# Routing in pieces under the shared expert of a mixture-of-experts layer

## The diff under test

The shared steps are unrolled, and VectorE's routing is cut into pieces, one behind each step's own work: picks in steps 1 to 4, places in 5, the tile table in 6, one-hot matrices of three token tiles a step from step 7, the list in step 13, the shares in 14. TensorE's products for the routing follow in the same steps. The shared expert reads xn2 in SBUF. Its result goes from PSUM by ScalarE into yo, and GpSimd adds it to X. h takes one PSUM buffer (half of pC) instead of two; the other half of pC serves the routing. The one-hot matrices of a token tile are built by two operations instead of eight, in six buffers instead of two; ScalarE multiplies the token numbers in.

```diff
+HB = 6
-        in_tile = a2("in_tile", [P, 2, TOPK, P], F16)
-        tok_of = a2("tok_of", [P, 2, TOPK, RT], F16)
+        tok_of = a2("tok_of", [P, HB, TOPK, RT], F16)
+        in_tile = Arena(nc, a3.at)("in_tile", [P, HB, TOPK, P], F16)
...
+        FIRST_HOT, HOTS, GATHER_AT = 7, 3, 13
+        def hots(u):
+            first = HOTS * (u - FIRST_HOT)
+            return range(max(0, min(first, NT)), max(0, min(first + HOTS, NT)))
...   GpSimd
+            def add_shared(u):
+                pool.wait_ge(y_e, done(u))
+                pool.tensor_tensor(X[:, u, :], X[:, u, :], yo[:, u % 2], ALU.add).then_inc(y_added, 1)
+            for u in range(GATHER_AT):
+                add_shared(u)
             pool.wait_ge(shared_stored, 16)
             pool.wait_ge(rowtok_ready, 1)
-            for n in range(SHARED_T, ETILES):
+            gather_tile(SHARED_T)
+            add_shared(GATHER_AT)
+            gu_split(SHARED_T)
+            for u in range(GATHER_AT + 1, 2 * SHARED_T):
+                add_shared(u)
+            for n in range(SHARED_T + 1, ETILES):
                 gather_tile(n)
                 gu_split(n)
...   ScalarE
-            def y_keep(i, k):
+            def y_keep(i, k, stored):
                 act.wait_ge(dn_e, done(u, 3))
...
+                else:
+                    act.wait_ge(y_added, done(u - 2))
                 act.activation(yo[:, q], pD[:, q], ACT.Copy).then_inc(y_e, 1)
+            def tokens_of(t):
+                act.wait_ge(hot_ready, t + 1)
+                if t >= HB:
+                    act.wait_ge(hot_used, t - HB + 1)
+                act.activation(flat(tok_of[:, t % HB]), flat(tok_of[:, t % HB]), ACT.Copy, scale=tokid[:, t:t + 1]).then_inc(tok_ready, 1)
...   VectorE
-                for k in range(TOPK):
-                    dve.tensor_scalar(in_tile[:, t % 2, k], iotap[:, :], slot_lo[:, k, t:t + 1], None, ALU.is_equal)
-                    ins = dve.tensor_scalar(tok_of[:, t % 2, k], iotap[:, 0:RT], slot_hi[:, k, t:t + 1], tokid[:, t:t + 1],
-                                            ALU.is_equal, ALU.mult)
+            def hot(t):
+                if t >= HB:
+                    dve.wait_ge(hot_used, t - HB + 1)
+                dve.tensor_tensor(in_tile[:, t % HB], iotap[:, :].unsqueeze(1).to_broadcast([P, TOPK, P]),
+                                  bc(slot_lo[:, :, t], [P, TOPK, P]), ALU.is_equal)
+                dve.tensor_tensor(tok_of[:, t % HB], iotap[:, 0:RT].unsqueeze(1).to_broadcast([P, TOPK, RT]),
+                                  bc(slot_hi[:, :, t], [P, TOPK, RT]), ALU.is_equal).then_inc(hot_ready, 1)
...
-            for i, k, looped in shared_steps(dve):
-                step(i, k, looped, routed=False)
-                add_shared(i, k - 1)
+            for i, k, looped in flat_steps():
+                u = 4 * i + k
+                step(i, k, looped, routed=i == S_LOOPS)
+                if u == 1:
+                    biased()
+                if u <= TOPK:
+                    pick(u - 1)
+                if u == TOPK:
+                    chosen()
+                if u == TOPK + 1:
+                    places()
+                    halves_of_slots()
+                if u == TOPK + 2:
+                    tile_table()
+                for t in hots(u):
+                    hot(t)
+                if u == GATHER_AT:
+                    rows_of_tokens()
+                if u == GATHER_AT + 1:
+                    shares()
...   TensorE
+                rows = xr[:, wp, q] if routed else xn2[:, u]
-                pe.wait_ge(h_lo_e, done(u - 2))
+                pe.wait_ge(h_lo_e, done(u - 1))
-                    ins = pe.transpose(pC[0:FH, q, c * P:(c + 1) * P], hh[:, q, c * FH:(c + 1) * FH], ident[:, :])
+                    ins = pe.transpose(pC[0:FH, 0, c * P:(c + 1) * P], hh[:, q, c * FH:(c + 1) * FH], ident[:, :])
+            pe.wait_ge(sc_ready, 1)
             x_turn(0, 0)
...
+            for i, k, looped in flat_steps():
+                u = 4 * i + k
+                step(i, k, looped, next_routed=u + 1 >= 2 * SHARED_T)
+                if u == TOPK:
+                    places()
+                for t in hots(u - 1):
+                    rows_of(t)
```

More of the change, by code:

```diff
@@ L314, in build @@
         etab_ready, shared_stored = sem("etab_ready"), sem("shared_stored")
-        hot_ready, hot_used, rowtok_ready = sem("hot_ready"), sem("hot_used"), sem("rowtok_ready")
+        hot_ready, tok_ready, hot_used, rowtok_ready = sem("hot_ready"), sem("tok_ready"), sem("hot_used"), sem("rowtok_ready")
         ew_loaded = [sem(f"ew_loaded{p}") for p in range(2)]
-        xr_loaded = [sem(f"xr_loaded{p}") for p in range(2)]
         row_gathered = [[sem(f"row_gathered{p}{q}") for q in range(2)] for p in range(2)]
@@ L384, in build, with flat_steps @@
         S_LOOPS = 2 * SHARED_T // 4 - 1
[L386 to L394, removed]
+        def flat_steps():
+            for u in range(1, 4 * S_LOOPS + 5):
+                yield (u - 1) // 4, (u - 1) % 4 + 1, True
         def routed_steps(eng):
@@ L491, in _ @@
             sp.dma_start(eb[:, :], e_bias.rearrange("(o f) -> o f", o=1).to_broadcast([P, NE])).then_inc(rout_loaded, 16)
[L493 to L500, removed]
             def load_weights(i, m, e=None):
@@ L524, in _ @@
             sp.wait_ge(shared_stored, 16)
[L525 to L530, removed]
             sp.wait_ge(etab_ready, 1)
@@ L587, in _ @@
         def _(pool):
-            for s in (gw_lo, dw_lo, fw_lo, fh_lo_ready):
+            for s in (gw_lo, dw_lo, fw_lo, fh_lo_ready, y_added):
                 pool.sem_inc(s, 2)
@@ L765, in _ @@
         def _(act):
-            act.sem_inc(y_e, 2 + 2 * SHARED_T)
+            act.sem_inc(y_e, 2)
             for s in (gw_hi, dw_hi, x_hi_e, sg_e, h_hi_e,
@@ L895, in h_split @@
                 act.wait_ge(dn_e, done(u - 2, 3))
-                act.activation(flat(h_hi[:, q]), pC[0:FH, q, 0:2 * P], ACT.Copy).then_inc(h_hi_e, 1)
-            def y_keep(i, k):
+                act.activation(flat(h_hi[:, q]), pC[0:FH, 0, 0:2 * P], ACT.Copy).then_inc(h_hi_e, 1)
+            def y_keep(i, k, stored):
                 u, q = 4 * i + k, k % 2
                 act.wait_ge(dn_e, done(u, 3))
-                act.wait_ge(ys_written[q], 16 * (2 * i + k // 2 + 1 - SHARED_T))
-                act.activation(yo[:, q], pD[:, q], ACT.Copy).then_inc(y_e, 1)
+                if stored:
+                    act.wait_ge(y_added, done(2 * SHARED_T - 1))
+                    act.wait_ge(ys_written[q], 16 * (2 * i + k // 2 + 1 - SHARED_T))
+                else:
+                    act.wait_ge(y_added, done(u - 2))
+                act.activation(yo[:, q], pD[:, q], ACT.Copy).then_inc(y_e, 1)
+            def tokens_of(t):
[3 more added lines that the diff above has]
+                act.activation(flat(tok_of[:, t % HB]), flat(tok_of[:, t % HB]), ACT.Copy, scale=tokid[:, t:t + 1]).then_inc(tok_ready, 1)
             def step(i, k, looped, routed, stored):
@@ L907, in step @@
                     x_split(i, k + 1)
+                if not stored:
+                    for t in hots(4 * i + k - 1):
+                        tokens_of(t)
                 if routed and k % 2 == 1 and (looped or 2 * i + (k + 1) // 2 < ETILES) and not kept(i, (k + 1) // 2):
@@ L912, in step @@
                 silu(i, k)
-                if stored:
-                    y_keep(i, k - 1)
+                y_keep(i, k - 1, stored)
             act.wait_ge(sc_done, NT)
@@ L926, in _ @@
             silu(0, 0)
[L927 to L930, removed]
+            for i, k, looped in flat_steps():
+                step(i, k, looped, routed=i == S_LOOPS, stored=False)
             for i, k, looped in routed_steps(act):
@@ L933, in _ @@
             h_split(0, HALVES - 1)
-            y_keep(0, HALVES - 1)
+            y_keep(0, HALVES - 1, True)
             stage_end(act, 3)
@@ L1013, in _ @@
         def _(dve):
-            for s in (y_added, x_lo_e, hh_e, h_lo_e, o_added, fh_ready):
+            for s in (x_lo_e, hh_e, h_lo_e, o_added, fh_ready):
                 dve.sem_inc(s, 2)
@@ L1186, in _, with biased, pick @@
                 norm_r(g)
[L1187 to L1190, removed]
             iot = iotam[:, :].unsqueeze(1).to_broadcast([P, NT, NE])
-            for k in range(TOPK):
+            def biased():
+                dve.wait_ge(rout_loaded, 32)
+                dve.wait_ge(consts_ready, 3)
+                dve.wait_ge(sc_ready, 1)
+                steps(dve.tensor_tensor(sw[:, :, :], sc[:, :, :], eb[:, :].unsqueeze(1).to_broadcast([P, NT, NE]), ALU.add))
+            def pick(k):
                 steps(dve.tensor_reduce(mx[:, :], sw[:, :, :], AX.X, ALU.max))
@@ L1198, in _ @@
                 steps(dve.tensor_tensor(oh[:, k], iot, bc(ix[:, :], [P, NT, NE]), ALU.is_equal))
-                steps(dve.scalar_tensor_tensor(out=flat(sw[:, :, :]), in0=flat(oh[:, k]), scalar=NEG, in1=flat(sw[:, :, :]),
```

(115 more changed lines are left out.)

## What the kernel has to compute

```python
x = hidden_states.reshape(-1, 512)                       # 2048 tokens, after layernorm
scores = sigmoid(x @ router_w.T)                         # 2048 x 16
_, topk_idx = top_k(scores + e_bias[None, :], 4)
topk_w = take_along_axis(scores, topk_idx, axis=1)
topk_w = topk_w / (topk_w.sum(axis=-1, keepdims=True) + 1e-20)
routed = sum over experts of combine * (silu(x @ g.T) * (x @ u.T)) @ d.T     # inner width 192
shared = silu(x @ shared_gate_w.T) * (x @ shared_up_w.T) @ shared_down_w.T
x = x + routed + shared
```

## Baseline

| what | value |
|---|---|
| median of three runs | 1528.84 us |
| profiled execution, its own time | 1526.11 us |
| its span in the profile | 1524.4 us |
| TensorE busy | 1264.2 us, 83% of the span |
| VectorE busy | 745.1 us, 49% |
| ScalarE busy | 569.9 us, 37% |
| GpSimd busy | 659.4 us, 43% |
| chain that ended last | TensorE 67%, VectorE 13%, DMA 9% |

### Profiler output for the unedited kernel

One profiled execution on the slowest core, in us unless ns is written; L12 is line 12 of the kernel. 1 busy time (PEld: TensorE's weight loads), 2 busy tenths in 40 slices (PEclk: granted clock), 3 DMA queues, 4 the chain that ended last, 5 costly groups with the idle time before them and its releaser, 6 DMA issues.

```text
span 1524.4 us, 21979 instructions
## 1 busy us (share of the span) xinstructions
PE 1264.2 (83%) x7439; PEld 1072.0 (70%) x7439; DVE 745.1 (49%) x1286; ACT 569.9 (37%) x978; POOL 659.4 (43%) x400
## 2 busy tenths in 40 slices
PE   6456619059999999999991767799999999999998
PEld 2245519039888998898881555688888888888886
DVE  5359994874544454444444899642222222222222
ACT  1456612113566666666662333422212111211211
POOL 0089921300576776766755783313233231321311
PEclk9779965559999999999996788899999999999999
DMA  6188422102588888888885562301010010100002
GB/s 233 48 237 252 143 63 78 61 14 89 169 255 261 263 268 256 258 262 258 253 262 193 172 200 62 124 0 42 1 42 29 13 41 0 41 0 0 0 28 83
DMA packets 82418, 192.68 MB, mean 126 GB/s; under 512 B 10976, under 2 KB 27360, under 8 KB 82368
## 3 DMA queue, kind: packets, MB, share of 16 engines
q1 hardware_dynamic: 69728, 150.60, 30.7%
q0 software_dynamic: 12640, 41.43, 9.0%
HBM read 158.44 MB, written 33.55 MB: 126 GB/s over the span
## 4 chain that ended last, share of the span: by engine, by line
PE 67%; DVE 13%; DMA 9%; issue 4%; ACT 3%; POOL 3%; SPq 1%; DVEq 0%; ACTq 0%; POOLq 0%
PE pB L1459 8%; PE pB L1460 8%; PE pB L1461 8%; DMA Ys<-yo 6%; PE pA L1459 4%; PE pA L1460 4%; PE pA L1461 4%; PE pD L1459 4%; PE pD L1461 4%; PE pD L1460 4%; DVE X L1313 2%; PE pA L1601 2%; PE pC L1460 2%; PE pC L1459 2%; PE pC L1461 2%
## 5 line engine op out<-in xcount | busy, mean ns | idle before, releaser
L754 POOL TENSOR_TENSOR fh_lo<-fh,fh_hi 128x512 fp32r<-128x512 f32 x64 | 81.6, 1297 | 400.1 <-ACT fh_hi L995 400.1
L691 POOL TENSOR_TENSOR gu_lo<-gu_raw,gu_hi 128x1536 fp32r<-128x1536 f32 x49 | 171.1, 3492 | 137.7 <-ACT gu_hi L872 137.7
L1418 DVE TENSOR_TENSOR fh<-fsg,pB 128x512 f32<-128x512 f32 x64 | 44.0, 688 | 321.7 <-ACT fsg L991 321.7
L991 ACT ACTIVATE fsg<-pA 128x512 f32<-128x512 f32 x64 | 38.4, 599 | 404.8 <-PE pB L1461 404.8
L711 POOL DMA_INDIRECT xr<-Xt,rowtok x94 | 119.8, 1275 | 123.4 <-PE pA L1601 102.2
L1459 PE MATMUL pB<-gu_hi,x_hi 128*128 128x384 f32 x440 | 158.5, 360 | 0.6 <-DVE x_lo L1253 0.6
L1460 PE MATMUL pB<-gu_lo,x_hi 128*128 128x384 f32 x440 | 148.8, 338 | 0.0
L1461 PE MATMUL pB<-gu_hi,x_lo 128*128 128x384 f32 x440 | 148.4, 337 | 0.0
L1259 DVE TENSOR_TENSOR hh<-sg,pB 128x192 f32<-128x192 f32 x110 | 39.0, 354 | 140.7 <-ACT sg L890 140.7
L1459 PE MATMUL pA<-f_hi,w_hi 128*128 128x512 f32 x256 | 100.5, 393 | 0.0
L1460 PE MATMUL pA<-f_lo,w_hi 128*128 128x512 f32 x256 | 100.2, 391 | 0.0
(11 more groups left out here) (266 smaller groups left out, 3228.6 us busy)
## 6 DMA issues: line engine op xcount, KB each, us to landing
gu_raw<-gate_upT SPq DMA_DIRECT2D x49, 768.0 KB, 5.6
Ys<-yo SPq DMA_DIRECT2D x94, 256.0 KB, 4.5
dn_raw<-downT SPq DMA_DIRECT2D x49, 384.0 KB, 7.0
Mb<-M_dram SPq DMA_DIRECT2D x8, 2048.0 KB, 11.6
X<-x SPq DMA_DIRECT2D x4, 1024.0 KB, 11.6
ctxTb<-ctxT SPq DMA_DIRECT2D x4, 1024.0 KB, 13.0
cx<-ctx SPq DMA_DIRECT2D x16, 256.0 KB, 6.1
WQb<-W_dram SPq DMA_DIRECT2D x16, 256.0 KB, 5.7
```

Of the source, the lines that this page charges most:

```text
L691: pool.tensor_tensor(gu_lo[:, p], gu_raw[:, p], gu_hi[:, p].bitcast(F32), ALU.subtract).then_inc(gw_lo, 1)
L754: pool.tensor_tensor(fh_lo[:, k % 2, j], fh[:, j], fh_hi[:, k % 2, j].bitcast(F32), ALU.subtract).then_inc(fh_lo_ready, 1)
L1418: dve.tensor_tensor(fh[:, j], fsg[:, j], pB[:, j], ALU.mult).then_inc(fh_ready, 1)
```

## On the chip

Faster: a run takes 1.1% less time than it did.

| | before | after |
|---|---|---|
| median | 1528.51 us, four runs, 1524.91 to 1530.39 | 1508.98 us, four runs, 1503.89 to 1513.67 |
| span of the profiled execution | 1524.4 us | 1508.5 us |

The ratio is 0.9885, with a 95% interval of 0.9861 to 0.9908: about 1.2% faster, or 19.5 us by the medians. The prediction was 1507 us.

The account below looks back on a forecast made before the run. The prediction took VectorE alone to bound the kernel between the router's scores and the shared expert. Its terms, 57 - 28 - 7 = 22 us gained, gave 1507 us, 1490 to 1521 in 8 of 10 cases.

Parts of the forecast that it names:

- The start: Scores to hh of half tile 0: routing moves under the shared steps, hh 0 at about 280 us, a gain of 57.
- The sixteen steps: Shared expert's steps, now VectorE's with routing pieces added: about 95 us instead of 67, 28 more.
- GpSimd's additions colliding with VectorE: In the shared steps, GpSimd's additions hold up VectorE's operations: about 1 us in each of ten steps.
- the steps' forecast: Per shared step: VectorE's own 1.5 us plus a routing piece, with gaps 4.3 to 6 us, two of 8 to 10.
- The wait for the second row gather: After the shared steps, routed tiles wait for row gathers, the second queued behind the last additions: about 7 us.
- The rival: Shared steps: TensorE stays at granted clock 0.50, steps of 8.3 us, about 1550 us; slower by over 0.5%: 0.06.
- The sum: Whole kernel: 57 - 28 - 7 = 22 us gained.

## Review

### Why the prediction was right, and where a step of it missed

**The main cause, shown:** the kernel is 19.5 us faster (1508.98 us after 1528.51, ratio 0.9885) because the routing now runs under the sixteen steps of the shared expert. Before, VectorE did it alone for 61 us between the scores and the first shared step, with TensorE busy for 8.5 of the 60 us from 270 us on. With the routing alone put back ahead of these steps, and all else of the change kept, the kernel took 0.9993 (0.9978 to 1.0007) of the time before: the gain was gone.

**The start, forecast 57 us earlier:** right. From the scores to the first hidden product (hh) of the shared expert the kernel took 67.96 us before and 11.18 after, 56.8 less. That mark itself came at 284.4 us where about 280 was forecast, since the scores came 4.6 us later.

**The sixteen steps, forecast at 95 us instead of 67, set by VectorE:** right. They took 94.7 us. VectorE was busy 10.00 of 10 us in the one-hot steps, and TensorE waited 12.8 us in ten places for VectorE's low half of h. Two steps took 10.29 and 9.54 us, where 8 to 10 were forecast for two: in the first TensorE waits 3.7 us for VectorE's choices and its next products come behind the counts, in the second VectorE computes the places.

**Of these, about 10 us for GpSimd's additions colliding with VectorE, one in each of ten steps:** right. In ten steps of the changed kernel one VectorE operation is held, about 10 us in sum. Without the additions the sixteen steps took 83.67 us, 11.0 less, and the kernel 0.9813 of the time before. In the traces a one-hot operation that meets GpSimd's addition takes 1.64 us instead of 0.54 and ends 0.4 us behind it (339.20 after 338.79 us). The Trainium skill, "SBUF — State Buffer", section "Who interferes with whom", says that an operation of VectorE with two inputs in SBUF contends with a GpSimd operation that reads SBUF, that one of VectorE in a mode that uses both ports contends with GpSimd, each for a whole instruction, and that on trn2 a reduction never does. The trace agrees: a reduction took its plain 1.22 us at 368.49 us under an addition on GpSimd, and a scalar addition behind it 3.30 instead of 0.17, ending at 373.34 with GpSimd's subtraction at 373.30.

**What the steps' forecast left out:** the shares, six operations in step 14. One of them was held 3.30 us by GpSimd's weight subtraction, and the step took 7.85 us where 4.3 to 6 were forecast. With the shares moved to the end of the stage the kernel took 0.9834 of the time before instead of 0.9885. The step behind the places also took 7.33 us, with the granted clock at 0.66 after TensorE had waited for VectorE. That the sum came out at 94.7 all the same is luck in part: 95 us less two steps of 9 leaves 5.5 us for each of the others. These two steps took 4.2 us more than that, and the first step and the last two plain ones, at 3.75, 4.31 and 4.34 us, took 4.1 less.

**The wait for the second row gather, forecast at 7 us, behind the last additions in GpSimd's queue:** right for the wait. The step took 11.88 us, 6.3 more than before and 7.8 more than a plain one, and with the first two gathers moved ahead of the last three additions it took 4.22. The additions' own time is little of it: with them left out, but their waits for the shared results kept, the step still took 10.25 us. What the forecast does not tell is how little of the wait can be won. With the gathers moved the kernel was at 0.9864, not told from 0.9885 by its interval: GpSimd's operations met VectorE's shares instead, one of which was now held 5.35 us. With the shares out of the way too it was at 0.9819, and of the 7.8 us some 2.5 were net, by one execution of each kernel. In the steps around the first routed tiles TensorE then waited 2.2 us for gathered rows and 0.7 to 2.0 us for GpSimd's weight subtractions.

**The rival, TensorE staying at half its clock:** did not come. The granted clock was 1.00 and 0.91 in the picks and 1.00 in the one-hot steps, with TensorE 88% busy where it was 1.00, and it had been 0.50 at 98% busy during the scores.

**The sum:** -56.8 + 28.7 + 6.3 = -21.7 us, forecast -22. The profiled spans differ by 15.9 because the scores, ahead of the change, came 4.6 us later in that execution and the part behind ended 1.2 us later. Why they came later is not settled; in all seven profiled kernels that hold the change or most of it they came 1.6 to 5.8 us later than before. The runs give 19.5.

### What to carry to other kernels

When serial work of one engine is put under a stage that another engine bounds, price the stage anew as the longer of the two, piece by piece: here a start 57 us earlier cost 29 us in longer steps.

### What the runs showed of the hardware that was not expected

In the cases seen, an operation of VectorE that is held is not let in between GpSimd operations that follow each other closely. In the kernel with the gathers moved, an addition to 16 elements, 0.17 us alone, took 5.35 us across a gather's issue, an addition (1.30) and a subtraction (3.42), and ended only with the last. Before the change a comparison of 0.43 us took 5.37 across two subtractions, as the timeline of that kernel shows:

```profile
274.64 5.37 DVE L1198 TENSOR_TENSOR oh<-iotam,ix 128x256 f32<-128x256 f32 x1
...
273.83 2.52 POOL L696 TENSOR_TENSOR dn_lo<-dn_raw,dn_hi 96x1024 fp32r<-96x1024 f32 x1
276.32 3.41 POOL L691 TENSOR_TENSOR gu_lo<-gu_raw,gu_hi 128x1536 fp32r<-128x1536 f32 x1
```

The granted clock cannot be read off TensorE's busy time: it was 0.50, 1.2 GHz, between 240 and 250 us before the change with TensorE busy 9.78 of 10 us, and 1.00, 2.4 GHz, in the shared steps after it, between 340 and 350 us, with TensorE busy 8.87 of 10.
